# A recommendation tower on one core: pair products moved inside SBUF, and twelve picked tables instead of thirteen

## The edit

- Twelve tables are picked (one medium table instead of two) and fourteen are gathered. The pass of the medium table thus has one table and not two.
- The low part of a table is made in two halves, each with its own count of the semaphore; all halves of a pass stand in front of its one-hots.
- The pair products go from `gram` to `pairs` by SBUF-to-SBUF DMAs, in eight blocks of columns per tile, packed into three chunks of up to 128 rows. Tiles 0 to 2 use SyncE's queue; the last tile uses SyncE's, ScalarE's and GpSimd's.
- Layer 2 now yields the hidden units on partitions, its ReLU is shared by ScalarE and VectorE, and layer 3 is a matmul. The filler matmuls before the last tile's pair layer are gone.
- The order of TensorE's, VectorE's and ScalarE's programs is changed. The pair layer of tile 2 stands in front of the last quartet's transpose of tile 3, and the last tile's Gram pieces follow each other without other work between them.

```diff
-KEEP_WARM = 10
-PICKED_MEDIUM = 2
+PICKED_MEDIUM = 1
+COLUMN_BLOCKS = ((0, 4), (4, 4), (8, 4), (12, 4), (16, 4), (20, 2), (22, 2), (24, 2))
+CHUNK_BLOCKS = ((1, 4), (2, 3), (0, 5, 6, 7))
+def block_rows(n_features, b):
+    first, width = COLUMN_BLOCKS[b]
+    return (n_features - 1 - first) * width
+def block_place(n_features, b):
+    for c, members in enumerate(CHUNK_BLOCKS):
+        if b in members:
+            return c, sum(block_rows(n_features, other) for other in members[:members.index(b)])
...
+        def move_block(engine, t, b, moved=None):
+            first, width = COLUMN_BLOCKS[b]
+            c, row = block_place(NF, b)
+            engine.dma_start(pairs[row:row + block_rows(NF, b), c, t * P:(t + 1) * P],
+                             gram[QUAD * t + first + 1:QUAD * t + NF, first:first + width, :]).then_inc(moved or pairs_moved[t][c], 16)
...
-                write_first_rows(sp, m)
-                write_other_rows(sp, m)
-                write_turned_columns(sp, m)
-                for c in range(KC):
-                    read_pairs(sp, m, c)
+                for b in (1, 4, 2, 3, 0, 5, 6, 7) if t < LAST else (1, 2, 0):
+                    move_block(sp, t, b)
...
+            for b in (6, 7):
+                move_block(pool, LAST, b, small_blocks_moved)
...
+                for k in range(N1):
+                    half, i = reader(m, k)
+                    pe.wait_ge(h1_made_dve if half else h1_made_act, NH * m + i + 1)
+                    for n in range(N2):
+                        last = nc.tensor.matmul(h2_products(n), w2_sb[:, k, n * P:(n + 1) * P], h1[m][:, k, :],
+                                                start=k == 0, stop=k == N1 - 1)
...
+                for n in range(N2):
+                    pe.wait_ge(h2_made[n], m + 1)
+                    last = nc.tensor.matmul(y_ps[m], w3_sb[:, n:n + 1], h2[m][:, n, :], start=n == 0, stop=n == N2 - 1)
...
             transpose_quartet(3, 2)
+            for c in range(KC):
+                layer1_pairs(2, c)
             transpose_quartet(3, 3)
-            for i in range(PIECES):
-                gram_piece(3, 0, i)
-            layer1_pairs(2, 0)
-            for i in range(PIECES):
-                gram_piece(3, 1, i)
-            layer1_pairs(2, 1)
-            layer1_pairs(2, 2)
-            layer1_dense(LAST_PORTION)
+            for k in range(BLOCKS):
+                for i in range(PIECES):
+                    gram_piece(3, k, i)
             layer2(2)
-            for m in range(3):
-                turn_y(m)
-            for _ in range(KEEP_WARM):
-                nc.tensor.matmul(transposed_ps[0][:, 0, :], identity[:], identity[:], start=True, stop=True)
+            layer1_dense(LAST)
+            for m in range(LAST):
+                layer3(m)
             for c in range(KC):
-                layer1_pairs(LAST_PORTION, c)
-            layer2(LAST_PORTION)
-            turn_y(LAST_PORTION)
+                layer1_pairs(LAST, c)
+            layer2(LAST)
+            layer3(LAST)
...
+            def make_pass_of_two(p):
+                g = passes[p][0]
+                make_low(g, 0, 0)
+                make_low(g, 0, 1)
+                make_low(g, 1, 0)
+                make_low(g, 1, 1)
+                make_onehots(p)
...
             evacuate(3, 2)
+            relu1(2)
             evacuate(3, 3)
...
+            for b in (4, 3, 5):
+                move_block(nc.scalar, LAST, b)
```

More of the change, by code:

```diff
@@ L52, in dlrm_tower @@
     FIRST_PICK = NG + 1
-    assert D == P and B == 512 and NF == 27 and KP == FC * ND and TILES == 4 and N1 == 4 and N2 == 2 and NQ == 4
+    assert D == P and B == 512 and NF == 27 and KP == P and KC == len(CHUNK_BLOCKS) and TILES == 4 and N1 == 4 and N2 == 2 and NQ == 4
     MEDIUM = range(SINGLES + 2, SINGLES + 2 + PICKED_MEDIUM)
@@ L84, in dlrm_tower, with samples_of, low_half, low_base @@
     assert pick_tables.shape[0] == sum(table_rows(NP - 1))
[L86 to L91, removed]
+    LAST = TILES - 1
+    def samples_of(t):
+        return slice(t * P, (t + 1) * P)
+    def low_half(k):
+        return chunks_of_table(k) // 2
+    def low_base(g):
+        return 2 * sum(len(groups[h]) for h in range(g))
+    def low_count(g, c):
+        return low_base(g) + len(groups[g]) * (c // low_half(groups[g][0]) + 1)
+    def low_count_of_table(k):
+        g = next(g for g in range(GROUPS) if k in groups[g])
+        return low_base(g) + len(groups[g]) + groups[g].index(k) + 1
     with ExitStack() as ctx:
@@ L122, in dlrm_tower @@
         gram = sb("gram", [P, NF, P])
-        pairs = [sb(f"pairs{t}", [KP, KC, P]) for t in range(TILES)]
+        pairs = sb("pairs", [P, KC, B])
         w_pairs_sb = sb("w_pairs_sb", [KP, KC, H1])
@@ L126, in dlrm_tower, with tower @@
         w2_sb = sb("w2_sb", [P, N1, H2])
[L127 to L136, removed]
+        columns_sb = sb("columns_sb", [P, N1 + 2 * N2])
+        b1_sb = columns_sb[:, 0:N1]
+        b2_sb = columns_sb[:, N1:N1 + N2]
+        w3_sb = columns_sb[:, N1 + N2:N1 + 2 * N2]
+        def tower(buffer, first, n):
+            return table[buffer][:].rearrange("p c d -> p (c d)")[:, first:first + n * P].rearrange("p (n s) -> p n s", s=P)
+        h1 = [tower(t // 2, (t % 2) * N1 * P, N1) for t in range(TILES)]
+        h2 = [tower(0, 2 * N1 * P, N2), tower(1, 2 * N1 * P, N2), tower(2, 0, N2), tower(2, N2 * P, N2)]
+        y_row = table[2][:].rearrange("p c d -> p (c d)")[0:1, 2 * N2 * P:2 * N2 * P + B]
         transposed_ps = [psum(f"transposed_ps{i}", [P, T_PER_BANK, P]) for i in range(T_BANKS)]
@@ L140, in dlrm_tower, with h1_products_of_first_two, h2_products, reader @@
         picked_ps = [psum(f"picked_ps{i}", [P, 2, B]) for i in range(2)]
[L141 to L148, removed]
+        y_ps = [transposed_ps[1 - t // LAST][:].rearrange("p n s -> p (n s)")[0:1, samples_of(t)] for t in range(TILES)]
         def h1_products(m, n):
+            if m == LAST:
+                bank = (gram_ps[0], gram_ps[1], picked_ps[PASSES % 2][:, 0, :], picked_ps[PASSES % 2][:, 1, :])[n]
+                return bank[:, 0:P]
             half, i = divmod(n, NH)
[L153 to L157, removed]
+            first = (2 * i + m % 2) * P
+            return picked_ps[PASSES % 2][:, half, first:first + P]
+        def h1_products_of_first_two(n):
+            half, i = divmod(n, NH)
+            return picked_ps[PASSES % 2][:, half, 2 * i * P:2 * (i + 1) * P]
+        def h2_products(n):
+            return picked_ps[1 - PASSES % 2][:, n, 0:P]
+        def reader(m, n):
+            return (n % 2, n // 2) if m == LAST else divmod(n, NH)
+        def read_by(m, half):
+            return [n for n in range(N1) if reader(m, n)[0] == half]
         table_loaded = [sem(f"table_loaded{i}") for i in range(RAW)]
@@ L294, in _ @@
             sp.dma_start(w2_sb[:], w2.rearrange("(c p) n -> p c n", p=P)).then_inc(weights_loaded, 16)
[L295 to L303, removed]
-                write_first_rows(sp, m)
-                write_other_rows(sp, m)
-                write_turned_columns(sp, m)
-                for c in range(KC):
-                    read_pairs(sp, m, c)
[L309 to L317, removed]
+            sp.dma_start(columns_sb[:], columns).then_inc(weights_loaded, 16)
+            for t in range(TILES):
+                sp.wait_ge(gram_copied_act, BLOCKS * (t + 1))
+                sp.wait_ge(gram_copied_dve, BLOCKS * (t + 1))
+                for b in (1, 4, 2, 3, 0, 5, 6, 7) if t < LAST else (1, 2, 0):
+                    move_block(sp, t, b)
             sp.wait_ge(y_copied, 2)
@@ L360, in pick_begin @@
                 pe.wait_ge(hi_made, hi_count(groups[g][-1]))
-                pe.wait_ge(lo_made, hi_count(groups[g][-1]))
             def pick_next(p, c):
+                g = passes[p][0]
+                if p < A_PASSES and c % low_half(groups[g][0]) == 0:
+                    pe.wait_ge(lo_made, low_count(g, c))
                 if c < dve_chunks(p):
@@ L418, in gram_piece, with layer1_dense_of_first_two @@
                     last.then_inc(gram_done, 1)
-            def layer1_dense(m):
[L421 to L432, removed]
+            def layer1_dense_of_first_two():
+                pe.wait_ge(weights_loaded, 16 * N_WEIGHT_DMAS)
+                pe.wait_ge(weights_summed, 1)
+                pe.wait_ge(dense_loaded, 16)
+                pe.wait_ge(picked_copied, PASSES - 1)
+                for n in range(N1):
+                    nc.tensor.matmul(h1_products_of_first_two(n), w_dense_sb[:, 0, n * P:(n + 1) * P], dense_sb[:, 0:2 * P],
+                                     start=n % NH == 0, stop=False, skip_group_check=True)
+            def layer1_dense(m):
+                pe.wait_ge(h1_made_act, NH * m)
+                pe.wait_ge(h1_made_dve, NH * m)
+                if m == LAST:
                     pe.wait_ge(gram_copied_act, BLOCKS * TILES)
@@ L436, in layer1_dense @@
                 for n in range(N1):
```

(136 more changed lines are left out.)

142 lines of the change are left out of this document (49 added, 93 removed).

## The program it belongs to

```python
e = jnp.stack([tbl_0[ids[:, 0]], ..., tbl_25[ids[:, 25]]], axis=1)
combined = jnp.concatenate([dense[:, None, :], e], axis=1)
interactions = jnp.einsum('bfd,bgd->bfg', combined, combined)
z = jnp.concatenate([dense, interactions[:, iu, ju]], axis=1)
h = jnp.concatenate([z, dense], axis=1)
h = jnp.maximum(h @ W_top1 + b_top1, 0.0)   # 607 x 512
h = jnp.maximum(h @ W_top2 + b_top2, 0.0)   # 512 x 256
y = h @ W_top3                              # 256 x 1
```

## Baseline

| | us |
|---|---|
| median of 3 runs | 113.44 (113.04 to 114.21) |
| profiled execution | 113.6 |
| its span | 111.7 |
| PE busy | 101.0 (90%) |
| DVE busy | 72.3 (65%) |
| ACT busy | 56.6 (51%) |
| POOL busy | 61.0 (55%) |

### Profiler output for the unedited kernel

The page is one execution under the profiler, slowest core; times in us unless marked ns, Lnnn a source line. Parts: engine busy times, 40 slices in busy tenths (PEclk is TensorE's granted clock), DMA queues, the critical chain, the costliest instruction groups (busy, mean ns, idle before and its releaser), DMA issues.

```text
span 111.7 us, 3586 instructions
## 1 busy us (share of the span) xinstructions
PE 101.0 (90%) x1560; PEld 86.5 (77%) x1560; DVE 72.3 (65%) x131; ACT 56.6 (51%) x82; POOL 61.0 (55%) x60
## 2 busy tenths in 40 slices
PE   4999997899999999999999989899999696597980
PEld 4965875788888888999988979798799586477950
DVE  0399999999999998599946464275574642122032
ACT  5395679989967594799715415032332032200030
POOL 3378878778778787688876777777500000000000
PEclk9999999999999999999999999999999999999998
DMA  2996999997775859999521244355415110331000
GB/s 59 322 378 133 276 377 342 328 322 255 216 296 177 323 227 279 327 283 270 164 51 48 53 94 145 105 99 127 117 44 107 39 49 6 53 95 44 0 0 1
DMA packets 8167, 18.52 MB, mean 166 GB/s; under 512 B 1798, under 2 KB 3970, under 8 KB 8044
## 3 DMA queue, kind: packets, MB, share of 16 engines
q1 hardware_dynamic: 6192, 14.48, 41.8%
q0 software_dynamic: 1664, 3.41, 10.5%
q10 hardware_dynamic: 296, 0.41, 1.4%
HBM read 16.93 MB, written 1.36 MB: 164 GB/s over the span
## 4 chain that ended last, share of the span: by engine, by line
PE 77%; DMA 9%; DVE 5%; issue 4%; ACT 2%; DVEq 0%; ACTq 0%
PE picked_ps L351 38%; PE gram_ps L415 11%; PE picked_ps L450 8%; PE picked_ps L467 7%; DMA table<-pick_tables 6%; PE transposed_ps L399 5%; DMA wanted<-pick_ids 3%; PE picked_ps L438 3%; PE gram_ps L450 2%; PE transposed_ps L579 2%; DVE onehot_dve L596 1%; DVE table_lo L601 1%; ACT table_hi L695 1%; DVE feat L614 1%; PE gram_ps L438 1%
## 5 line engine op out<-in xcount | busy, mean ns | idle before, releaser
L338 POOL DMA_INDIRECT rows<-tbl,ids_sb x52 | 60.2, 1157 | 18.3 <-issue 15.5
L351 PE MATMUL picked_ps<-onehot_dve,table_hi 128*128 128x512 f32 (+1 forms) x123 | 40.4, 352 | 1.3 <-DVE onehot_dve L596 1.1
L351 PE MATMUL picked_ps<-onehot_dve,table_lo 128*128 128x512 f32 (+1 forms) x123 | 39.0, 342 | 0.0
L596 DVE TENSOR_SCALAR onehot_dve<-wanted,row_small 128x512 fp32r<-128x512 int32 (+1 forms) x63 | 30.5, 545 | 6.5 <-DMA wanted<-pick_ids 4.6
L351 PEld LDWEIGHTS picked_ps<-onehot_dve,table_hi 128*128 128x128 f32 x123 | 23.0, 188 | 5.8 <-ACT feat L733 1.3
L351 PEld LDWEIGHTS picked_ps<-onehot_dve,table_lo 128*128 128x128 f32 x123 | 23.0, 188 | 3.1 <-DVE table_lo L601 0.4
L744 ACT COPY gram<-gram_ps 27x432 f32<-27x432 f32 x16 | 8.1, 508 | 24.7 <-PE gram_ps L415 24.6
L620 DVE COPY gram<-gram_ps 27x432 f32<-27x432 f32 x16 | 9.7, 607 | 10.8 <-PE gram_ps L415 10.6
L601 DVE TENSOR_TENSOR table_lo<-table,table_hi 128x1024 fp32r<-128x1024 f32 (+2 forms) x14 | 16.3, 1178 | 0.3 <-ACT table_hi L695 0.2
L695 ACT CAST table_hi<-table 128x1024 fp32r<-128x1024 f32 (+1 forms) x12 | 12.8, 1086 | 6.4 <-PE picked_ps L351 5.1
L415 PE MATMUL gram_ps<-feat 128*27 128x27 f32 x1024 | 13.0, 192 | 2.8 <-issue 1.8
(11 more groups left out here) (42 smaller groups left out, 72.8 us busy)
## 6 DMA issues: line engine op xcount, KB each, us to landing
table<-pick_tables SPq DMA_DIRECT2D x10, 512.0 KB, 5.8
wanted<-pick_ids SPq DMA_DIRECT2D x5, 512.0 KB, 5.9
table<-pick_tables SPq DMA_DIRECT2D x2, 640.0 KB, 6.8
rows<-tbl,ids_sb POOLq DMA_INDIRECT x52, 4.9
w_pairs_sb<-w_pairs SPq DMA_DIRECT2D x1, 702.0 KB
pairs<-gram_dram SPq DMA_DIRECT2D x11, 58.5 KB
gram_dram<-gram SPq DMA_DIRECT2D x4, 153.0 KB
table<-pick_tables SPq DMA_DIRECT2D x2, 256.0 KB, 4.1
```

The lines of the kernel that those rows point to most:

```text
L338: pool.indirect_dma_start(rows[t % (TILES - 1)][:, f, :], None, tables[f], bass.IndirectOffsetOnAxis(ap=ids_sb[:, t * NG + f:t * NG + f + ...
L351: last = nc.tensor.matmul(picked_ps[p % 2][:, a, 0:width], part[g % 2][:, a * n + c, :], onehot[:, a, 0:width], start=c == 0 and part is t ...
L596: dve.tensor_scalar(onehot_dve[m % DVE_RING][:, 0:n, 0:width], wanted[i][:, 0:n, samples], row_numbers(g)[:, c:c + 1], None, ALU.is_equal) ...
```

## A guess before measuring

It took tile 3's gathers, then the pair products' trip through DRAM, as the bound: 94 + 4.6 + 0.9 + 3.9 = 103.4 us of span, the time 1.9 us above it; predicted 105.2 us, range 102.5 to 108.5.

## Measured

Slower: a run takes 1.8% more time than it did.

The changed kernel takes 115.86 us (115.09 to 116.07, 4 executions), the kernel before 113.62 us beside it: a ratio of 1.0185 with a 95% interval of 1.0112 to 1.0257. The range of the prediction, 102.5 to 108.5 us, does not hold it. (Some executions of a kernel take over 1.5% longer than its fastest one, most of them at a lower clock of TensorE; the ratios are taken without them.)

What follows compares the result with a forecast made beforehand.

Steps and rivals of the forecast that it cites:

- Step 1: Medium pass on TensorE: the 4.7 us saved only bring earlier arrival at later gathers; last Gram starts near 89.3 us, as now.
- the forecast's mechanism: Tile 3: TensorE arrives early and waits for gathers, the last issued near 84 us and landed near 87.
- Step 2: Last Gram: no longer cut by eight pair matmuls, it takes about 2.9 us, or 4 with a pause.
- the 4.7 that the forecast had summed: Last Gram and its copies: start near 89.3 us, copies done at the 94 us used in the sum.
- Step 3: Behind the last Gram copies: after 4.6 us of direct moves only eight pair matmuls remain, about 0.9 us instead of 2.84.
- the forecast's 3.9: End of the kernel: ReLU, layer 2, layer 3, copy and output take about 3.9 us.
- The forecast's case for a slower kernel: Last gather lands in 8.1 us, moves take 8.2 us, TensorE ends at half clock: about 115 us; slower, chance 0.02.

## Looking back

### Why the prediction was wrong

**Main cause.** The forecast was 105.2 us (102.5 to 108.5), an end near 103.4 us of span. The kernel took 115.86 us, beside 113.62 us for the kernel before; its span ended at 114.2 us and not at 111.7. Behind the copies of the last Gram the change won 4.0 us; the last Gram itself started 6.0 us later than before, and that is the loss. Of the 6.0 us, 3.6 are the order of TensorE's program: the pair layer of tile 2, which waits for moves, stands in front of the last transposes and thus of the last Gram. From the third quartet of tile 3 to the last Gram, TensorE needs 5.3 us so, against 1.7 before and 1.7 with that order alone undone. The other 2.4 us were lost before that point. Behind the last Gram a second hold-up stands ready, on ScalarE: 3.3 us of issuing moves in front of a ReLU on which TensorE's later program waits.

With both undone, and every other part of the change kept, the kernel took 0.974 of the time before (0.961 to 0.988, from two of five executions) instead of 1.0185 (1.0112 to 1.0257), and 0.980 (0.975 to 0.985) with the low parts made whole as well. With thirteen tables picked, where TensorE's clock was full in both profiles, undoing both took the ratio from 1.0166 to 0.9978. Undoing the order alone gave 1.0067, because ScalarE's hold-up (a wait of 2.36 us) and a lowered clock then took its place. Giving ScalarE's moves to GpSimd's queue alone showed no gain (114.3 to 117.5 us), but at a lowered clock, so the price of the issue alone stays open.

**Step 1 that failed: the saved matmuls only let TensorE "arrive early at gathers that come later".** The forecast let the gathers set the start of the last Gram, and gave the 4.7 us of saved matmuls no further part. Its premise, that the kernel before waits for the gathers of tile 3 in its last third, is not in the trace: TensorE came to them at 87.58 us and did not wait. In the changed kernel the last gather came later than forecast (issued at 86.4 us, not 84), but TensorE came later still: to the third quartet of tile 3 at 90.0 us, not near 85, and it waited for no gather there or later. Its lead of 4.5 us at 33 us had shrunk by 2.58 us at a wait for gathers of tile 1, at 45 us. Between 48 and 90 us another 3.8 us went, 3.3 of them in the Gram matmuls of the first three tiles, which kept TensorE for 14.1 us instead of 10.8 at full clock; why is open. Then came the pair layer, with 0.74 us of waiting for the eighth of eight moves that SyncE issues one after the other in some 6.6 us, and its ReLU ahead of the last eviction. The last Gram started at 95.3 us and not 89.3. The forecast had counted the pair layer and the ReLU, but from 85 us on.

```profile
85.43 6.58 SPq L260 DMA_DIRECT2D pairs<-gram  x8
```

With order and issue put right, and whole low parts, the last Gram started at 89.1 us, after a wait of 1.15 us for the last gathers: the forecast's mechanism, which the kernel reaches only then. There the picked table counted too: with thirteen picked in the same order 0.998, with twelve 0.974 to 0.980.

**Step 2: the last Gram "runs through in about 2.9 us, or 4 with a pause like the present one".** From the start of the last Gram to the end of its copies it was 6.7 us, against the 4.7 that the forecast had summed and 6.3 before. Without other matmuls between its pieces the Gram stops for 2.47 us shortly before its end. All five profiled kernels with an uninterrupted last Gram show 2.17 to 2.47 us there. The kernel before had one pause of 1.08 us inside its last Gram and one of 1.27 us in the pair matmuls behind it, so taking the pair matmuls out from between saved nothing.

**Step 3: "Only the last chunk's eight matmuls remain then".** From the copies to the first pair matmul it took 4.5 us, as forecast (4.6). But not for the forecast's reason, the moves: TensorE was busy all that time with layer 2, the dense part and layer 3 of the earlier tiles, which stand in front in its program, for three microseconds of it at half clock. At full clock ScalarE's ReLU would have held it nearly as long: with thirteen tables picked and nothing else altered, TensorE waited 1.33 us for it, and the first pair matmul came 4.4 us after the copies. All 24 pair matmuls then followed, 2.9 us instead of 0.9. The rest, ReLU to output, took 4.7 us; the forecast's 3.9 names no rows.

The sum of the misses: 6.0 (start of the last Gram) + 2.0 (Gram and copies) + 2.0 (24 matmuls) + 0.8 (rest) - 0.1 = 10.7 us of the 10.8. (The forecast's own terms, 103.4 and 1.9, add up to 105.3 us.)

**Luck.** The forecast's case for a slower kernel, about 115 us at a chance of 0.02, comes near the time, but not by its conditions: the last gathers landed in 2.6 us and not 8.1, and 4.5 us passed between copies and pair matmuls and not 8.2. Only the half clock came, and it cost little, as ScalarE's ReLU would have taken its place.

**What was right.** The way from the last copies to the end is shorter, by 4.0 us (16.16 to 12.14), and still by 2.6 to 3.4 us when the pair layer of tile 2 goes back behind the last Gram (13.5 us with twelve tables and whole low parts, 12.7 with thirteen tables). No run parts the direct moves from the new layers 2 and 3 in this. That no more was won there is a matter of TensorE's program: with order and issue put right the last pair layer starts 5.9 us after the copies (101.2, 95.3 us), behind the remaining pair layer and layer 2 of tile 2.

**What stays open.** Why the Gram matmuls of the first tiles take longer in the new order; how the 3.5 us split by which the last Gram starts later with thirteen picked tables (half are lost before 51 us); how much of the 4.4% between 1.0185 and 0.974 is the clock's; and whether half or whole low parts matter in the order of the change as given: that run scatters from 113.13 to 115.79 us.

### What to carry to other kernels

Before a wait is made the base of a forecast, look for it in the trace: a late transfer that nobody waits for sets nothing. Before a saving is priced at the place where it lands, follow the engine's whole program from there on: what stands in front of the critical instruction in program order counts, also if it is only a wait for something cheap. A shorter transfer helps only as far as the engine that needs it has no other work to do meanwhile; move work from before the wait into it, and keep the issuing of transfers off a queue whose engine has a result to deliver. Undo two suspects together as well as singly: here one cause hid the other, and both hid the gain of a third part. Look at the clock of each execution before a ratio is put down to an edit.

### What the runs showed of the hardware that was not expected

- **Pauses of TensorE in a dense run of short matmuls.** The DMA view of 97.5 to 98.5 us in the changed kernel has one packet, in slice 17 of 40, thus at 97.9 us:

```profile
DMA  0000000000000000900000000000000000000000
...
q8 instruction: 1, 0.02, 8.0%
```

 It is a packet of the instruction queue, 0.02 MB; TensorE stood from 98.07 to 100.54 us. The Trainium skill, "Runtime: NRT & Kernel Launch", section "Instruction fetch mechanics", says that engines refill their instructions in blocks of 256 by a queue of their own, and that this is hidden behind the pace of issue. The last Gram is 256 matmuls with as many weight loads, thus two such blocks. In all eleven pauses of over 1 us at the end of these traces TensorE goes on 2.3 to 2.8 us after one packet of that queue (here 97.9 and 100.54 us, in the kernel before 90.7 and 93.05 us). If the pauses are waits for the fetch, they do not agree with its being hidden; that they are is read from the times alone, and no run took the fetch away.
- **A lower clock after some pauses.** Between 100.8 and 106.6 us the mean granted clock was 0.71, after TensorE had stood still for 2.47 us; from 102 to 105 us it was 0.50, the level of 1.2 GHz. The sixteen matmuls of layer 2 took 2.76 us, against 1.95 at 87 us at full clock. The pause alone does not bring this about: in both runs with thirteen tables and the change's order, TensorE stood still for 2.17 and 2.26 us at the same place and the clock stayed full.

```profile
102.00:105.00 3.00, 3.00 (x15) 2.89 (x14) 0.41 (x2) 0.00 (x0) 1.22 (x2) 0.50 0.19 42
100.80:106.60 5.80, 5.80 (x37) 5.04 (x37) 1.57 (x3) 1.38 (x3) 1.22 (x2) 0.71 0.16 37
```

 (Stretch, its length, busy us and instructions of PE, PEld, DVE, ACT and POOL, clock, DMA share, GB/s.)
- **The issue of moves of 512-byte rows.** One costs 0.67 to 1.01 us on SyncE's queue, 0.75 to 1.68 on ScalarE's and 0.60 to 0.63 on GpSimd's, of durations as the profile gives them:

```profile
L260 SPq DMA_DIRECT2D pairs<-gram x27: 672/817/1011, 62.1 to 103.9; - x27
...
L260 ACTq DMA_DIRECT2D pairs<-gram x3: 747/837/1682, 102.1 to 104.7; - x3
L260 POOL DMA_DIRECT2D pairs<-gram x2: 601/616/632, 102.8 to 103.5; - x2
```

- **Long gathers early in the program.** Between 8.6 and 20.1 us, with VectorE busy almost without a break, three gathers took 4.37, 3.67 and 2.80 us; late ones, beside an often idle VectorE, take 0.94. The Trainium skill, "SBUF — State Buffer", section "SBUF: two separate sides", says that VectorE, in some of its instructions, and GpSimd share a pair of ports under an exclusive lock, and that GpSimd cannot write a transfer's descriptors while VectorE holds it. The trace does not bear this out: from 30 to 40 us VectorE is busy all 10.00 us, with the same kinds of instructions, and the gathers there take 0.94 to 1.36 us. What makes the three long is open.
